# Four orders of one step list, and one copy moved from ScalarE to VectorE, in a gated four-layer block on eight cores

## The edit

Five edits. The turned context (`turn_c`) goes behind the gates on TensorE and ScalarE, its low half and the first keys (`k` 0) behind the statistics of norm f0. Weight piece 5 goes behind the first routing, its low half behind the statistics of norm f1. The low halves of keys come one place later each, keys 3 and values 0 behind the second routing, and values 1 is computed after the experts, with values 2 and 3. The fp4 weight operations are 4, 4, 4, 4, 5, 5, 4 and 0 for the eight experts, where they were 4 in seven and 2 in the last. In the turn of norm a2 ScalarE writes only the fp32 tile, and VectorE copies it to fp16 before it subtracts.

```diff
--- before.py
+++ after.py
@@ -140,24 +140,25 @@
     o += [("norm", "c")] + both("leaky") + both("square0") + [("piece", 0), ("piece_low", 0), ("exp_scale", 0)]
     o += [("gates_x", 0), ("bias", 0)] + both("exp0") + both("mix0") + [("bias_low", 0), ("gates_bias", 0), ("norm_end", "c")]
     o += [("gate_tanh", 0), ("rec", 0), ("piece", 1), ("piece", 2), ("piece", 3)] + both("weigh0") + [("piece_low", 1), ("piece_low", 2)]
-    o += both("turn_w0") + [("turn_c", 0)] + both("gates0") + [("turn_c_low", 0), ("piece_low", 3), ("k", 0)]
-
-    o += both("combine0") + [("norm", "f0"), ("piece", 4), ("k_low", 0), ("norm_end", "f0"), ("piece_low", 4)] + turn("f0")
-    o += [("logits0", 0), ("base_x", 0), ("piece", 5), ("piece_low", 5), ("route", "0"), ("lora_scale", 0)] + both("lora") + both("base0")
-
-    o += [("k", 1)] + both("add_base0") + [("norm", "a1"), ("k_low", 1), ("k", 2), ("norm_end", "a1")]
-    o += [("norm", "f1"), ("k_low", 2), ("k", 3), ("norm_end", "f1"), ("v", 0), ("v", 1)] + turn("f1")
-    o += [("k_low", 3), ("v_low", 0), ("logits1", 0), ("v_low", 1), ("route", "1"), ("h", 0), ("h", 1), ("h", 2)]
+    o += both("turn_w0") + both("gates0") + [("turn_c", 0), ("piece_low", 3)]
+
+    o += both("combine0") + [("norm", "f0"), ("piece", 4), ("turn_c_low", 0), ("k", 0), ("norm_end", "f0"), ("piece_low", 4)] + turn("f0")
+    o += [("logits0", 0), ("base_x", 0), ("route", "0"), ("piece", 5), ("lora_scale", 0)] + both("lora") + both("base0")
+
+    o += [("k", 1)] + both("add_base0") + [("norm", "a1"), ("k_low", 0), ("k", 2), ("norm_end", "a1")]
+    o += [("norm", "f1"), ("piece_low", 5), ("k", 3), ("norm_end", "f1"), ("v", 0)] + turn("f1")
+    o += [("k_low", 1), ("k_low", 2), ("logits1", 0), ("route", "1"), ("h", 0), ("h", 1), ("h", 2), ("k_low", 3), ("v_low", 0)]
 
 
     fill = [pieces(6 + 2 * e, min(8 + 2 * e, len(PIECES))) for e in range(E)]
+    early = (2, 2, 2, 2, 3, 3, 3, 0)
     for e in range(E):
-        o += [("h", u) for u in (2 * e + 3, 2 * e + 4) if u < NU] + [("o", e)] + fill[e] + weight_ops(2)
-        o += ([("add_o", e - 1)] if e else []) + weight_ops(2)
-
-    o += [("v", 2), ("v", 3), ("k3", 0), ("v3", 0), ("add_o", E - 1)]
-
-    o += [("norm", "a2"), ("v_low", 2), ("norm_end", "a2"), ("v_low", 3)] + turn("a2") + [("k3_low", 0), ("v3_low", 0), ("bq", 0)] + [("q", 0), ("q", 1), ("s", 0), ("e", 0)]
+        o += [("h", u) for u in (2 * e + 3, 2 * e + 4) if u < NU] + [("o", e)] + fill[e] + weight_ops(early[e])
+        o += ([("add_o", e - 1)] if e else []) + weight_ops(early[e] and 2)
+
+    o += [("v", 1), ("v", 2), ("v", 3), ("k3", 0), ("v3", 0), ("add_o", E - 1)]
+
+    o += [("norm", "a2"), ("v_low", 1), ("norm_end", "a2"), ("v_low", 2)] + turn("a2") + [("v_low", 3)] + [("k3_low", 0), ("v3_low", 0), ("bq", 0)] + [("q", 0), ("q", 1), ("s", 0), ("e", 0)]
     for j in range(NJ + 3):
         o += [("q", j + 2)] * (j + 2 < NJ) + [("p", j)] * (j < NJ) + [("s", j + 1), ("e", j + 1)] * (j + 1 < NJ)
         o += [("av", j - 1), ("heads", j - 1)] * (0 <= j - 1 < NJ) + [("turn_o", j - 2)] * (0 <= j - 2 < NJ)
@@ -558,8 +559,7 @@
                     if n == "a2":
 
                         b = until_filled(act, "turn", k)
-                        a.activation(col(QTF, j), b[:, 0:P], ACT.Identity, bias=vec("ln_l_b"), scale=vec("ln_l_w"))
-                        a.activation(col(QTH, j), b[:, 0:P], ACT.Identity, bias=vec("ln_l_b"), scale=vec("ln_l_w"))\
+                        a.activation(col(QTF, j), b[:, 0:P], ACT.Identity, bias=vec("ln_l_b"), scale=vec("ln_l_w"))\
                             .then_inc(EV["qT_high"], 1)
                     elif n == "f1":
                         high(("turn", k), col(QTF, j), "qT_f1")
@@ -843,6 +843,8 @@
                     no = 2 * QT_STEPS.index(n) + j + 1 if n in QT_STEPS else 0
                     if n == "a2":
                         dve.wait_ge(EV["qT_high"], no)
+                        n = mark(V.tensor_copy(col(QTH, j), col(QTF, j)))
+                        after(n)
                         V.tensor_tensor(col(QTL, j), col(QTF, j), col(QTH, j), ALU.subtract).then_inc(EV["qT_low"], 1)
                     elif n != "f1":
                         low(("turn", k), col(QTL, j), col(QTH, j), "qT_low", "qT_high", no)
```

## What the kernel has to compute

```python
x = x + tanh(g_xattn[0]) * L0_xattn(layernorm(x), ctx)   # cosine-like attention over ctx, then gates
x = x + tanh(g_ffn[0])   * L0_ffn(layernorm(x))          # base matrix + 8 LoRA experts, top 2
x = x + tanh(g_xattn[1]) * L1_xattn(layernorm(x), ctx, ctx)   # q * (scan of k*v, decay 0.9)
x = x + tanh(g_ffn[1])   * L1_ffn(layernorm(x))          # 8 experts 128 -> 512 -> 128, top 2, all computed
x = x + tanh(g_xattn[2]) * L2_xattn(layernorm(x), ctx)   # 16 heads of 64, own layernorm of x and ctx
x = x + tanh(g_ffn[2])   * L2_ffn(layernorm(x))          # fp4-quantised weights and activations, 352 wide
x = x + tanh(g_xattn[3]) * L3_xattn(layernorm(x), ctx)   # one head of 128
x = x + tanh(g_ffn[3])   * L3_ffn(layernorm(x))          # 8 experts 128 -> 64 -> 128 and a shared one

def L2_xattn(latents, context, ...):
    lat, ctx = layernorm(latents) * ln_l_w + ln_l_b, layernorm(context) * ln_c_w + ln_c_b
    q, (k, v) = lat @ Wq, split(ctx @ Wkv)               # keys and values hang on the context alone
    attn = softmax(clip(q k^T / 8, -11, 11))
    return (attn v) @ Wo + bo
```

## Baseline

| what | value |
|---|---|
| median of three runs | 150.57 us |
| the profiled execution, its time | 150.85 us |
| its span on the slowest core | 149.0 us |
| TensorE matmul busy | 102.2 us (69%) |
| VectorE busy | 107.8 us (72%) |
| ScalarE busy | 76.6 us (51%) |
| GpSimd busy | 20.0 us (13%) |
| chain that ended last | VectorE 41%, TensorE 30%, issue 12%, ScalarE 10% |

### Profiler output for the unedited kernel

How to read it: one execution, slowest core, us unless ns; L and a number is a source line. 1 busy time by engine, 2 the same in 40 slices (tenths; PEclk the granted TensorE clock), 3 DMA queues, 4 the chain that set the end, 5 groups by cost and what they waited for, 6 DMA issues and landing times.

```text
span 149.0 us, 2517 instructions; the slowest of 8 cores (146.6 to 149.1 us)
## 1 busy us (share of the span) xinstructions
PE 102.2 (69%) x851; PEld 74.9 (50%) x851; DVE 107.8 (72%) x356; ACT 76.6 (51%) x188; POOL 20.0 (13%) x41
## 2 busy tenths in 40 slices
PE   0155764596999999994699898882290494629952
PEld 0033423265899999972356676661040382404541
DVE  2567898799247479898568999987859745556682
ACT  3269462164996676316797999930432111414330
POOL 7231001011000000001033543320100001010000
PEclk9999997579999999999758999998555559555699
DMA  4799999990000000000000000000000000000001
GB/s 92 166 281 286 321 322 342 308 325 18 0 0 0 4 0 0 0 0 2 4 0 0 4 0 4 2 4 0 0 0 0 0 2 0 0 0 0 0 4 35
DMA packets 3280, 9.42 MB, mean 63 GB/s; under 512 B 500, under 2 KB 1140, under 8 KB 3268
## 3 DMA queue, kind: packets, MB, share of 16 engines
q1 hardware_dynamic: 3268, 9.26, 20.5%
HBM read 9.13 MB, written 0.13 MB: 62 GB/s over the span
## 4 chain that ended last, share of the span: by engine, by line
DVE 41%; PE 30%; issue 12%; ACT 10%; DMA 3%; POOL 2%; POOLq 0%; SPq 0%; DVEq 0%; ACTq 0%
PE bank L1240 8%; PE bank L1248 6%; PE bank L1138 5%; DVE experts L1004 5%; DVE experts L1000 3%; DMA ctx_turned<-ctx_turned_dram 3%; PE bank L1124 2%; DVE experts L1010 2%; POOL rstd L504 2%; PE bank L1320 2%; PE bank L1126 2%; DVE experts L709 2%; PE bank L1125 2%; DVE x L992 2%; DVE stats L717 1%
## 5 line engine op out<-in xcount | busy, mean ns | idle before, releaser
L1138 PE MATMUL bank<-identity,normed 128*128 128x128 f32 x14 | 4.7, 385 | 20.6 <-DVE normed L839 15.6
L504 POOL TENSOR_TENSOR rstd<-var_eps,minus_half 128x2 f32<-128x2 f32 x8 | 5.6, 695 | 87.4 <-DVE var_eps L820 53.3
L852 DVE TENSOR_TENSOR weights_lo<-weights_stage,weights_hi 128x512 f16<-128x512 f32 (+4 forms) x17 | 9.9, 600 | 9.5 <-ACT weights_hi L536 9.4
L615 ACT ACTIVATE hidden<-bank,vectors 128x256 f32<-128x256 f32 x32 | 13.0, 478 | 6.8 <-PE bank L1240 6.6
L1248 PE MATMUL bank<-experts,hidden 128*128 128x128 f32 x128 | 16.4, 279 | 0.0
L1248 PEld LDWEIGHTS bank<-experts,hidden 128*128 128x128 f32 x128 | 16.0, 192 | 0.5
L1240 PE MATMUL bank<-qT_affine,experts 128*128 128x256 f32 x64 | 15.4, 386 | 0.0
L1138 PE MATMUL bank<-identity,experts 128*128 128x128 f32 x36 | 8.4, 337 | 10.0 <-DVE experts L755 5.7
L527 ACT ACTIVATE experts<-bank 128x256 f16<-128x256 f32 (+3 forms) x24 | 9.5, 405 | 10.0 <-PE bank L1138 9.2
L1138 PEld LDWEIGHTS bank<-identity,normed 128*128 128x128 f32 x14 | 2.2, 157 | 23.5 <-DVE normed L839 10.9
L1240 PEld LDWEIGHTS bank<-qT_affine,experts 128*128 128x128 f32 x64 | 11.6, 190 | 1.4
(11 more groups left out here) (276 smaller groups left out, 296.9 us busy)
## 6 DMA issues: line engine op xcount, KB each, us to landing
experts<-experts_dram SPq DMA_DIRECT2D x8, 512.0 KB, 12.6
weights_stage<-weights_dram SPq DMA_DIRECT2D x2, 640.0 KB, 19.2
weights_stage<-weights_dram SPq DMA_DIRECT2D x2, 512.0 KB, 7.2
weights_stage<-weights_dram SPq DMA_DIRECT2D x1, 580.0 KB, 19.7
fp_weight_rows<-fp_rows_dram SPq DMA_DIRECT2D x1, 576.0 KB, 17.0
weights_stage<-weights_dram SPq DMA_DIRECT2D x1, 424.0 KB, 6.3
weights_stage<-weights_dram SPq DMA_DIRECT2D x1, 320.0 KB, 19.7
bias_rows<-bias_rows_dram SPq DMA_DIRECT2D x1, 131.2 KB
```

The source lines that it names most:

```text
L615: z = a.activation(HF[:, k % NH, i * T:(i + 1) * T], b[:, i * T:(i + 1) * T], ACT.Gelu, bias=VEC[:, m:m + 1], scale=1.0)
L852: V.tensor_tensor(WL[:, c:c + n], STAGE[:, c:c + n], WH[:, c:c + n], ALU.subtract).then_inc(piece_low, 1)
L1138: i = nc.tensor.transpose(b[0:rows, n * P:(n + 1) * P], src, IDENT[:, :])
```

## Measured

Run time went up by 1.6%.

The changed kernel takes 153.46 us, the median of six runs (152.6 to 153.9), against 150.93 us for the kernel before in the same comparison. The ratio is 1.016, with a 95% interval of 1.013 to 1.0189: slower by 2.5 us. The profiled execution took 153.64 us, and its span is 151.9 us where it was 149.0.

What follows compares the result with a forecast made beforehand. Bound by x's chain through VectorE up to 36 us, TensorE to 66, then VectorE. Terms +0.2 - 0.45 + 0.1 = -0.15 us, -0.3 with some keys' delay absorbed: 150.3 us, range 149.1 to 151.3 (8 in 10).

Steps and rivals of the forecast that it cites:

- the experts would start 0.2 us later: At the start of the experts: after the keys' delay, half of it regained at the routing, a loss of about 0.2 us.
- The pause before the turn of norm f1: TensorE's pause there grows from 1.0 to 1.6 us; if the clock falls to 1.2 GHz, about 152.0 us.
- Gates and first keys: Ahead of the experts: about 0.2 us won at the combine, 0.5 lost at turn f0, half of that back by the routing.
- fp4 operations: VectorE at the end of the experts: one operation fewer after 60.3 us wins 0.45 us.
- Values 1 on TensorE: Behind the experts: adds 0.65 us to TensorE in a gap of 1.39 us, which is free.
- Turn of norm a2: Query tile ready some 0.35 us earlier, but values 3's low half takes about 0.45 back: net loss of 0.1 us.

## Looking back

### Why the prediction was wrong

It forecast 150.3 us, and the kernel takes 153.46. The direction was wrong, and the measured time lies 2.2 us above the top of the range.

**Main cause.** The change takes the low half of keys 0 behind norm a1 and not behind norm f0. Until that low half is taken, keys 0 hold PSUM bank 4, and in the ring of eight banks keys 1 are the next to use it. So keys 1 start on TensorE at 32.27 us and not 29.32 (a wait of 2.64 us), keys 1 to values 0 end at 37.34 us where the norm before the experts was ready about 2.3 us earlier (VectorE starts that norm at 34.64 us, and its first half takes some 0.35), and the experts, which keep TensorE busy to their end, start 2.9 us later, counted from norm a1 (8.08 against 5.20 us). Of these, 2.5 us are the turn of norm f1 starting later (6.50 against 3.98 us behind norm a1). The other 0.4 lie behind it: ScalarE now takes out values 0 just before the turn, and TensorE waits 0.73 us for it and not 0.20. The span grew by 2.9 us. With the ring moved on by one bank and every order kept, the kernel took 151.38 us. With the low half of keys 0 put ahead of the first routing it took 150.57 us, a ratio of 1.001. With only the low halves of the keys later and values 1 moved behind the experts, on the kernel before, it took 153.05 us. The kernel before took 150.5 us beside these three.

**The step that failed.** The prediction followed keys 0 forwards only: it asked when their operands were ready and what their matmuls delayed. It held that the experts would start 0.2 us later, and it set nothing down for taking the low halves of the keys later, though a bank is free only once its low half has been taken. It never asked what a later low half keeps occupied. The wait for the bank was missing from the sum, and with what followed from it the experts started 2.9 us later, against terms of 0.1 to 0.5.

**The clock's part.** The wait of 2.64 us would not have cost 2.9 us alone, since on the core profiled TensorE had 0.98 us of slack before the turn of norm f1, and values 1 (about 0.65 us) had left the stretch. Matmuls of 256 columns come 0.21 us apart there, which is 256 / 0.21 = 1.2 per ns or 1.2 GHz, and 0.11 us apart from 31.4 us on in the kernel before. TensorE was at the lower level already before keys 1, in the changed kernel as in the one before. In the changed kernel it did nothing from 29.6 to 32.27 us, and all of keys 1 to values 0 ran at 1.2 GHz: 5.07 us. On the one core of eight where the distance fell to 0.11 us while the keys still ran, the experts started 1.0 us earlier (7.06 against 8.08 us), after the same wait. With twelve matmuls put into the idle time, and the bank wait kept, they took 3.54 us, the experts started 1.65 us earlier (6.43 against 8.08 us) and the kernel took 151.03 us. Either remedy alone, another bank or a busy TensorE in the wait, brings back most of the loss. Mostly at the lower clock, but without the wait, nothing is lost: with the low half of keys 0 early, keys 1 to values 0 took 4.99 us and still ended 0.44 us before the norm was ready. The Trainium skill, "TensorE: Matmul & The Clock Gate", section "Wait — 56ns, not 53.3ns?", gives N ÷ 1.2 GHz as the distance of back-to-back matmuls of N columns while the array is cold. For 256 columns that makes an estimate of 0.213 us; the trace agrees with 0.21.

**The pause before the turn of norm f1.** The prediction named as its way to a slower kernel that this pause would grow from 1.0 to 1.6 us and that the clock would fall there. That is not what made the change slow: there was no such pause, TensorE arrived late, and the first twenty expert matmuls came at the full clock. They took 4.77 us and not 4.56, as TensorE stood some 0.2 us in their midst. This fits the same mechanism once more: by the ring the fourth block of hidden units takes the bank of keys 3, whose low half now ends at 41.58 us, behind the second routing. No run isolates it. The fall of the clock there does happen, though: with the ring moved on, the pause came back (1.12 us), the granted clock read 0.50 from 35 to 38 us, and the twenty matmuls took 6.25 us on two of the eight cores (pauses of 0.93 and 1.12 us) against 4.76 on the others. That costs those cores 1.5 us. The length of the pause does not decide it by itself, as two other cores had pauses of 1.90 and 1.93 us and took 4.76. That this is why the kernel took 151.38 us, and the one with the low half moved ahead 150.57, is only inferred; in the profiled execution the slowest core had a span of 149.3 us, and the slowest of the six without the fall 148.6.

**Gates and first keys.** Forecast: 0.2 us won at the gates, 0.5 lost on ScalarE, half of it back by the routing. The second combine did start 0.2 us earlier, 0.04 us behind the end of the gate's tanh where it was 0.24, and the turn of norm f0 was taken out by ScalarE at 24.60 us against 24.23, on a core whose input had come 0.27 us sooner: a slip of 0.64. The routing began at 26.02 against 25.91 us, so 0.38 us later. The mechanism was right, and the sizes were too small by 0.1 to 0.2.

**fp4 operations.** Forecast: 0.45 us won. From the end of the last expert on TensorE to the end of VectorE's last addition it was 1.31 us before (65.98 to 67.29) and is 1.04 after (69.17 to 70.21): 0.27 us. VectorE still came to the last expert's addition 0.43 us late (69.60), since the wait for a weight piece cast by ScalarE again released it late, at 63.50 us, and it had no gap from there on. One operation fewer stood behind that wait, as forecast, but it was one of the short kind, at 0.27 us, and not one of 0.47. Values 1 on TensorE was free as forecast: TensorE's wait before the turn of norm a2 shrank from 1.39 to 0.48 us.

**Turn of norm a2.** Forecast: 0.35 us won on the query tile, 0.45 given back behind values 3. From that last addition to the query's low half it took 4.34 us before (67.29 to 71.63) and 4.03 after (70.21 to 74.24), so 0.31 was won, and to the first score matmul 5.91 (73.20) and 5.95 (76.16), so 0.35 was given back. The mechanism holds, and both sizes are within 0.1 us.

So without the bank wait these edits come to about nothing, where 0.3 us was forecast: with the low half of keys 0 ahead of the first routing and all else as changed, the kernel took 150.57 us against 150.5 for the kernel before.

### What to carry to other kernels

Before a step that empties a buffer is moved later, find the next user of that buffer in the ring and ask when it wants to start: operands tell when work can start, and buffers tell when the work of others can. Idle TensorE time can have a second price, since the matmuls behind it may run at half the clock; work out a wait also with the work behind it at 1.2 GHz (5.07 us here, against 3.54 with TensorE kept busy).

### What was not expected of the hardware

Adding work made a kernel faster: twelve matmuls whose result is overwritten brought the changed kernel from 153.46 to 151.03 us.

The column of granted clock does not always tell the level at which matmuls run. In the changed kernel's slowest core it read 1.00 from 26 to 40 us, with matmuls of 256 columns 0.21 us apart until 36 us; the kernel before reads 0.50 from 26 to 31 us, with the same distance. The distance of matmuls is the safer sign.

GpSimd's small power operation (128x2) takes 0.69 us, but took 1.06 us in norm f1 of the changed kernel, where VectorE's filler is a weight piece's low half, with two operands in SBUF. With no filler there (the kernel before with only the low halves of the keys later and values 1 moved), or one that reads PSUM (the kernel before), it took 0.69. GpSimd's timeline of the changed kernel:

```profile
31.09 0.72 POOL L505 TENSOR_TENSOR rstd<-var_eps,minus_half 128x2 f32<-128x2 f32 x1 [8.01 <-DVE var_eps L820]
33.54 1.06 POOL L505 TENSOR_TENSOR rstd<-var_eps,minus_half 128x2 f32<-128x2 f32 x1 [1.73 <-DVE var_eps L820]
```

It delays VectorE's norm: the wait before it is 0.58 us, against 0.21 in the kernel before. With the ring of banks moved on, where TensorE waits for this norm, it shows in the chain: the experts start 5.43 us after norm a1 and not 5.20. The Trainium skill, "SBUF — State Buffer", section "SBUF: two separate sides", says that VectorE and GpSimd share a port pair as an exclusive lock, and that a VectorE operation with two SBUF inputs takes it against a GpSimd operation that reads SBUF. The trace agrees, 1.06 against 0.69 us; no run here isolates it.
